# First FFN's weights made in the last pair, its neighbours' masks and statistics moved, third group of keys rotated on DVE, rows normalised with one SBUF tensor

**Trace summary.** One profiled execution on the slowest core, in us unless ns is written; L12 is line 12 of the kernel. 1 busy time (PEld: TensorE's weight loads), 2 busy tenths in 40 slices (PEclk: granted clock), 3 DMA queues, 4 the chain that ended last, 5 costly groups with the idle time before them and its releaser, 6 DMA issues.

```text
span 798.5 us, 24209 instructions
## 1 busy us (share of the span) xinstructions
PE 715.7 (90%) x9208; PEld 583.9 (73%) x9208; DVE 571.6 (72%) x1597; ACT 414.7 (52%) x879; POOL 428.1 (54%) x494
## 2 busy tenths in 40 slices
PE   2598999999999999999999989999999999867565
PEld 2377878888887888888788868888888888644343
DVE  4566656876786687678668746667676766679996
ACT  2244345444454544445454434656566666448887
POOL 2664535755574575557457544555555555335540
PEclk9799789999999999999999999999999999979989
DMA  9300000000000000000000000000000000000001
GB/s 263 83 10 10 2 10 10 2 8 8 8 0 8 8 0 8 8 8 0 8 0 0 4 8 6 10 11 5 8 4 8 4 8 0 2 1 14 27 26 41
DMA packets 23388, 12.91 MB, mean 16 GB/s; under 512 B 6272, under 2 KB 22480, under 8 KB 23344
## 3 DMA queue, kind: packets, MB, share of 16 engines
q1 hardware_dynamic: 22528, 11.96, 5.5%
q10 hardware_dynamic: 816, 0.36, 0.2%
HBM read 10.21 MB, written 2.10 MB: 15 GB/s over the span
## 4 chain that ended last, share of the span: by engine, by line
PE 36%; POOL 25%; issue 23%; DVE 11%; ACT 2%; POOLq 1%; DVEq 0%; ACTq 0%
POOL a_turned L549 8%; POOL a_qr L550 7%; POOL a_k_turned L558 6%; PE bank L1537 5%; PE bank L1570 4%; POOL a_kr L559 3%; PE bank L1555 2%; PE bank L1513 2%; PE bank L935 2%; DVE f_h_max L1764 1%; PE bank L955 1%; PE bank L1601 1%; PE bank L975 1%; PE bank L1494 1%; PE bank L867 1%
## 5 line engine op out<-in xcount | busy, mean ns | idle before, releaser
L549 POOL TENSOR_TENSOR a_turned<-a_turned,a_rope 128x512 f32<-128x512 f32 x64 | 81.9, 1280 | 175.4 <-DVE a_turned L631 175.4
L786 ACT ACTIVATE a_probs<-bank 77x512 f32<-77x512 f32 x128 | 71.0, 592 | 66.9 <-PE bank L939 66.2
L767 ACT COPY a_vs<-bank 77x512 f32<-77x512 f32 x64 | 37.3, 583 | 105.2 <-PE bank L869 105.2
L628 DVE TENSOR_TENSOR a_straight<-bank,a_rope 128x512 f32<-128x512 f32 x64 | 44.0, 688 | 62.6 <-PE bank L869 58.5
L550 POOL TENSOR_TENSOR a_qr<-a_straight,a_turned 128x512 f32<-128x512 f32 x64 | 82.4, 1287 | 5.0
L656 DVE TENSOR_REDUCE a_am<-bank 128x6 bf16<-128x462 f32 (+1 forms) x96 | 50.3, 580 | 34.4 <-PE bank L913 34.4
L935 PE MATMUL bank<-a_qr,a_kr 64*77 64x128 f32 x1024 | 71.3, 279 | 2.2 <-ACT a_probs L786 0.6
L955 PE MATMUL bank<-a_vs,a_probs 77*64 77x65 f32 x2048 | 69.0, 226 | 3.5 <-DVE f_lora_aT L159 2.0
L955 PEld LDWEIGHTS bank<-a_vs,a_probs 77*64 77x64 f32 x2048 | 64.5, 141 | 7.5 <-issue 3.9
L935 PEld LDWEIGHTS bank<-a_qr,a_kr 64*77 64x77 f32 x1024 | 56.5, 145 | 16.7 <-ACT a_fold L781 8.5
L975 PE MATMUL bank<-a_wo,a_oTn 128*128 128x128 f32 x512 | 64.0, 278 | 0.0
(11 more groups left out here) (254 smaller groups left out, 1922.1 us busy)
## 6 DMA issues: line engine op xcount, KB each, us to landing
out<-x_all SPq DMA_DIRECT2D x8, 256.0 KB, 2.3
x_all<-in_x_dram SPq DMA_DIRECT2D x7, 256.0 KB, 5.3
a_ctx_in<-in_ctx SPq DMA_DIRECT2D x16, 77.0 KB
a_mask_in<-in_mask SPq DMA_DIRECT2D x16, 77.0 KB
a_wv<-in_ctx SPq DMA_DIRECT2D x16, 77.0 KB
a_wq<-in_Wq SPq DMA_DIRECT2D x1, 512.0 KB, 4.7
a_wk<-in_Wk SPq DMA_DIRECT2D x1, 512.0 KB, 6.4
a_wv<-in_Wv SPq DMA_DIRECT2D x1, 512.0 KB, 7.6
```

The lines of the kernel that those rows point to most:

```text
L549: steps.link(nc.gpsimd.tensor_tensor(tv, tv, rope[:, 1:2, :].broadcast_to([128, 4, S]), ALU.mult))
L628: steps.did(nc.vector.tensor_tensor(straight[k % 3][:].rearrange("p (n s) -> p n s", s=S), pv.rearrange("p (n s) -> p n s", s=S), rope[:, ...
L786: nc.scalar.activation(probs[:, 4 * g:4 * g + 4, :], ps[ST_BANK[g]][0:KL, :].rearrange("p (h s) -> p h s", s=S), ACT.Exp).then_inc(s_free[ ...
```

**Timings so far.**

| what | value |
|---|---|
| median of three runs | 795.41 us (794.9 to 795.66) |
| profiled execution: its time, its span | 800.38 us, 798.5 us |
| busy share of the span: PE, DVE, POOL, ACT | 90%, 72%, 54%, 52% |
| PE busy, 106 to 440 us (pairs 2 to 13) | 324.60 of 334 us, granted clock 1.00 |
| PE busy, 76 to 80 us (pair 1) | 2.00 of 4 us, clock 1.00 |
| PE busy, 80 to 88 us (pair 1) | 8.00 of 8 us, clock 0.57 |
| PE busy, 96 to 104 us (pair 1) | 7.65 of 8 us, clock 0.59 |
| PE busy, 464 to 472 us (end of pair 14) | 6.54 of 8 us, clock 0.79 |

**Reference program.**

```python
x = x + L0_xattn(layernorm(x), ctx, mask)          # 16 heads of 64, rotary positions on Q and K
x = x + L0_ffn(layernorm(x), kernel, bias, a, b)   # int4-quantised kernel, plus a low-rank product
x = x + L1_xattn(layernorm(x), ctx, mask1)         # 16 heads of 8
x = x + L1_ffn(layernorm(x), w_gate, w_up, w_down) # x is [32, 128, 128], ctx is [32, 77, 128]

def rope(x):
    x1, x2 = (x[..., 0::2], x[..., 1::2])
    return jnp.stack([x1 * cos - x2 * sin, x1 * sin + x2 * cos], axis=-1).reshape(x.shape)

def L0_ffn(x, kernel, bias, a, b):
    scale = jnp.max(jnp.abs(kernel)) / 7.0
    w = jnp.clip(jnp.round(kernel / scale), -8.0, 7.0) * scale
    return x @ w + bias + (x @ a) @ b
```

**Modification.** The quantisation of the first FFN's weights and their low-rank product go from pair 1 to the last pair, in bank 0 of the projections, with one semaphore for both transposes. The masks and first statistics of the second attention go from slot 0 of pair 14 to its slot 1. The third group of keys is rotated whole on DVE, partly in place in PSUM, and GpSimd rotates two groups; ScalarE's third cast waits for the bank to be freed. Rows are normalised by `tensor_scalar` with per-partition scalars where `scalar_tensor_tensor` read a broadcast one, and their scale is made in two operations. The variance's epsilon comes as an immediate (in four places; one is shown).

```diff
@@ -137,41 +137,42 @@
         self.nc, self.t = nc, t
         self.w_max, self.step, self.inverse = sb("w_max", [D, 1], F32), sb("step", [D, 2], F32), sb("inverse", [D, 1], F32)
         self.lora_aT = sb("lora_aT", [16, D], F32)
-        self.row_max, self.max_turned, self.max_read, self.lora_turned, self.lora_sbuf, self.lora_done, self.ready = (
+        self.row_max, self.turned, self.lora_sbuf, self.lora_done, self.ready = (
             ctx.enter_context(nc.semaphore("f0_" + n))
-            for n in ("row_max", "max_turned", "max_read", "lora_turned", "lora_sbuf", "lora_done", "w_ready"))
+            for n in ("row_max", "turned", "lora_sbuf", "lora_done", "w_ready"))
     def row_maxima(self, dve):
         dve.wait_ge(self.t["later_in"], self.t["later_all"])
         self.nc.vector.tensor_reduce(self.w_max[:], self.t["f0"]["w"][:], AX, ALU.max,
                                      apply_absolute_value=True).then_inc(self.row_max, 1)
-    def quantise(self, dve, steps, lora_bank, max_bank):
+    def quantise(self, dve, steps, bank):
         vector, w, step = self.nc.vector, self.t["f0"]["w"], self.step
-        dve.wait_ge(self.max_turned, 1)
-        steps.link(vector.tensor_reduce(step[:, 0:1], max_bank[:, 0:D], AX, ALU.max))
+        dve.wait_ge(self.turned, 1)
+        steps.did(vector.tensor_reduce(step[:, 0:1], bank[:, 0:D], AX, ALU.max))
+        vector.tensor_copy(self.lora_aT[:], bank[0:16, D:2 * D]).then_inc(self.lora_sbuf, 1)
+        steps.wait()
         steps.link(vector.tensor_scalar(step[:, 1:2], step[:, 0:1], 1.0 / 7.0, None, ALU.mult))
         steps.link(vector.reciprocal(self.inverse[:], step[:, 1:2]))
         steps.link(vector.tensor_scalar(w[:], w[:], self.inverse[:, 0:1], MAGIC, ALU.mult, ALU.add))
         steps.link(vector.tensor_scalar(w[:], w[:], MAGIC, 7.0, ALU.subtract, ALU.min))
-        steps.link(vector.tensor_scalar(w[:], w[:], -8.0, step[:, 1:2], ALU.max, ALU.mult))
-        dve.wait_ge(self.lora_turned, 1)
-        vector.tensor_copy(self.lora_aT[:], lora_bank[0:16, 0:D]).then_inc(self.lora_sbuf, 1)
-
-    def add_lora(self, dve, lora_bank):
+        steps.did(vector.tensor_scalar(w[:], w[:], -8.0, step[:, 1:2], ALU.max, ALU.mult))
+
+    def add_lora(self, dve, steps, bank):
         w = self.t["f0"]["w"]
+        steps.wait()
         dve.wait_ge(self.lora_done, 1)
-        self.nc.vector.tensor_tensor(w[:], lora_bank[:, D:2 * D], w[:], ALU.add).then_inc(self.ready, 1)
-
-    def turn(self, pe, lora_bank, max_bank):
+        self.nc.vector.tensor_tensor(w[:], bank[:, 2 * D:3 * D], w[:], ALU.add).then_inc(self.ready, 1)
+
+    def turn(self, pe, bank):
         tensor, ident = self.nc.tensor, self.t["ident"]
         pe.wait_ge(self.row_max, 1)
-        tensor.transpose(max_bank[:, 0:D], self.w_max[:].broadcast_to([D, D]), ident[:]).then_inc(self.max_turned, 1)
-        tensor.transpose(lora_bank[0:16, 0:D], self.t["f0"]["lora_a"][:], ident[:]).then_inc(self.lora_turned, 1)
-
-    def lora(self, pe, lora_bank):
+        tensor.transpose(bank[:, 0:D], self.w_max[:].broadcast_to([D, D]), ident[:])
+        tensor.transpose(bank[0:16, D:2 * D], self.t["f0"]["lora_a"][:], ident[:]).then_inc(self.turned, 1)
+
+    def lora(self, pe, bank):
         pe.wait_ge(self.lora_sbuf, 1)
-        self.nc.tensor.matmul(lora_bank[:, D:2 * D], self.lora_aT[:], self.t["f0"]["lora_b"][:], start=True,
+        self.nc.tensor.matmul(bank[:, 2 * D:3 * D], self.lora_aT[:], self.t["f0"]["lora_b"][:], start=True,
                               stop=True).then_inc(self.lora_done, 1)
...
@@ -564,7 +565,7 @@
             rope_turn(0, 0, k)
             if k == 1:
                 pre(1)
-        for k in range(3):
+        for k in range(2):
             rope_keys(0, 0, k)
         def slot(b, p, P, j, more):
...
@@ -574,13 +575,13 @@
                         rope_turn(p + 1, 1 - P, k)
                 if more_pre(p):
                     pre(p + 2)
+            elif more:
+                for k in range(2):
+                    rope_keys(p + 1, 1 - P, k)
                 if pair(p, PAIRS - 2):
                     t["start"].deviation(pool, 0)
-            elif more:
-                for k in range(3):
-                    rope_keys(p + 1, 1 - P, k)
-
-        pairs_loop(pool, slot, steps, 14)
+
+        pairs_loop(pool, slot, steps, 12)
     def vector(dve, second):
         steps = Steps(dve, dve_step)
...
@@ -599,15 +600,18 @@
             for j in range(2):
                 steps.did(nc.vector.bn_aggr(mv[:, j, :], st6[:, j, :]))
             steps.wait()
-            nc.vector.tensor_tensor(var[:], mv[:, :, 1], var[:], ALU.add).then_inc(stats_ready, 1)
+            nc.vector.tensor_scalar(var[:], mv[:, :, 1], EPS, None, ALU.add).then_inc(stats_ready, 1)
         def normalised_rows(p):
             steps.wait()
             dve.wait_ge(rstd_ready, p + 1)
-            steps.link(nc.vector.scalar_tensor_tensor(scale[:], kept[:], -1.0, rstd[:], ALU.is_ge, ALU.mult))
             for j in range(2):
-                last = nc.vector.scalar_tensor_tensor(xhat[:, j, :], x[:, 2 * p + j, :], mv[:, j, 0:1],
-                                                      scale[:, j:j + 1].broadcast_to([S, D]), ALU.subtract, ALU.mult)
+                steps.did(nc.vector.tensor_scalar(scale[:, j:j + 1], kept[:, j:j + 1], -1.0, rstd[:, j:j + 1],
+                                                  ALU.is_ge, ALU.mult))
+            steps.wait()
+            for j in range(2):
+                last = nc.vector.tensor_scalar(xhat[:, j, :], x[:, 2 * p + j, :], mv[:, j, 0:1], scale[:, j:j + 1],
+                                               ALU.subtract, ALU.mult)
                 if j == 0:
                     steps.did(last)
             last.then_inc(xhat_ready, 1)
...
@@ -636,13 +640,31 @@
             bk, n = T[0], 2 * (hi - lo)
             dve.wait_ge(a_full[bk], a_count(p, T) + 1)
-            dve.wait_ge(k_roped, 3 * p + max(k - 1, 0))
+            dve.wait_ge(k_roped, 2 * p)
             pv = pa[bk][:, 0:n * KL]
             sv = k_straight[k % 2][:, 0:n * KL].rearrange("p (n s) -> p n s", s=KL)
             steps.did(nc.vector.tensor_tensor(sv, pv.rearrange("p (n s) -> p n s", s=KL),
                                               rope[:, 2:3, 0:KL].broadcast_to([128, n, KL]), ALU.mult))
             nc.vector.stream_shuffle(k_turned[k % 2][:, 0:n * KL], pv,
                                      mask=[lane ^ 1 for lane in range(32)]).then_inc(a_free[bk], 1)
+
+        def rope_last_keys(p, P):
+            T, (lo, hi) = K_TASK[2], K_GROUPS[2]
+            bk, n = T[0], 2 * (hi - lo)
+            dve.wait_ge(a_full[bk], a_count(p, T) + 1)
+
+            dve.wait_ge(k_roped, 2 * p + 1)
+            pv = pa[bk][:, 0:n * KL]
+            view = lambda a: a[:, 0:n * KL].rearrange("p (n s) -> p n s", s=KL)
+            steps.link(nc.vector.tensor_tensor(view(k_turned[0]), view(pa[bk]),
+                                               rope[:, 3:4, 0:KL].broadcast_to([128, n, KL]), ALU.mult))
+            steps.did(nc.vector.tensor_tensor(view(pa[bk]), view(pa[bk]),
+                                              rope[:, 2:3, 0:KL].broadcast_to([128, n, KL]), ALU.mult))
+
+            steps.link(nc.vector.stream_shuffle(k_straight[0][:, 0:n * KL], k_turned[0][:, 0:n * KL],
+                                                mask=[lane ^ 1 for lane in range(32)]))
+            nc.vector.tensor_tensor(kr[P][:, lo:hi, :, :].rearrange("p t j s -> p (t j s)"), pv,
+                                    k_straight[0][:, 0:n * KL], ALU.subtract).then_inc(a_free[bk], 1)
         def maxima(b, P, j):
             for m in range(3):
...
@@ -691,10 +713,10 @@
         for k in range(2, Q_GROUPS):
             rope_queries(0, 0, k)
         masks(1, 1)
-        for k in range(3):
-            rope_keys(0, 0, k)
-            if k == 0:
-                normalised_rows(1)
+        rope_keys(0, 0, 0)
+        normalised_rows(1)
+        rope_keys(0, 0, 1)
+        rope_last_keys(0, 0)
         maxima(0, 0, 0)
         split_turned(1, 1)
...
@@ -703,18 +725,18 @@
         def slot(b, p, P, j, more):
             first = isinstance(b, int) and b == 0
             if j == 0:
-                if pair(p, 1):
-                    t["ffn_weights"].row_maxima(dve)
                 if last_pair(p):
+                    t["start"].rows(dve, steps, 0)
+                    t["ffn_weights"].quantise(dve, steps, pa[0])
                     next(second)
                 if more:
                     rope_queries(p + 1, 1 - P, 0)
                     rope_queries(p + 1, 1 - P, 1)
                 maxima(b + 1, P, 1)
+                if last_pair(p):
+                    t["ffn_weights"].add_lora(dve, steps, pa[0])
                 if not first:
                     residual(b - 1)
-                if pair(p, 1):
-                    t["ffn_weights"].quantise(dve, steps, po[1], po[0])
                 if last_pair(p):
                     next(second)
```

(36 more changed lines are left out.)

**Forecast.** TensorE was taken to bound the first attention. Terms 9.2 + 9.3 + 3.0 + 1 - 1 = 21.5 us off 795.4 gave 773.9 us; as a little may hide, 774.5 us was predicted, between 770 and 782 us.

**Effect.** The kernel now needs 2.5% less time.

The kernel after takes 775.86 us (median of 4 runs, 775.11 to 777.36) against 795.15 us (median of 4, 794.75 to 795.66). The ratio is 0.9754, 95% interval 0.9733 to 0.9774: 19.6 us less, 18.0 to 21.2 by the interval. Two single executions among the experiments, 1020.03 us (quantisation moved alone) and 1326.98 us (shorter rows alone), lie far above all the others in a slower state and enter no ratio.

What follows compares the result with a forecast made beforehand.

Steps and rivals of the forecast that it cites:

- 0.6 us were taken back: Whole forecast: the terms' sum gives 773.9 us; a little may hide behind the next wait, so 774.5 us.
- pair 1's quantisation: Pair 1: without TensorE's stops of 2.0 and 1.5 us, its excess of 9.3 us should go whole.
- pair 14's part: Pair 14: masks and statistics moved behind the maxima free 2.3 us, with its wait 3.0 us.
- the wait for the cast: Steady pairs: TensorE's score maxima wait for ScalarE's third key cast; removing it saves 0.66 us in 14 pairs, 9.2 us.
- the loss behind pair 14: Last pair: the quantisation goes into idle DVE time, with three small TensorE operations; 1 us lost.
- Shorter rows: DVE's row normalisation: with one SBUF tensor, rows and scale take about 1 us, 1.8 us less.
- The third group would be cast 1.3 us earlier: Third key group: rotated in four DVE operations, its cast comes about 1.3 us earlier, behind the second group's cast.
- The forecast's chain: Ahead of the third cast: DVE normalises rows, then rotates the third group, then GpSimd finishes it.
- The way to slower that was named: DVE operations delay the residual; values matmuls stop 1.5 us in 14 pairs, clock falls: about 843 us; slower 0.03.
- The start: Start of the kernel: the first keys of all should come about 1 us earlier.

**Why the forecast came out, and which of its steps did not.**

**The main cause.** TensorE sets the pace of the first attention, and it waited in every pair for the third group of keys. Rotating that group on DVE and shortening the row normalisation, together and without the rest of the change, took 795.68 to 782.70 us, ratio 0.9826 (0.9794 to 0.9858), about 13 of the 19.3 us. A pair went from 27.90 to 27.08 us. Neither of the two alone brought this: with the shorter rows alone a pair took 27.88 us, with the third group on DVE alone 27.97 us. Moving the quantisation alone gave 4.2 us (2.6 to 5.9), moving the masks and statistics alone 4.7 us (2.9 to 6.5), of which the trace shows 1.9 us in pair 14. The parts' medians add up to 20.8 us; two groups of runs of the unchanged kernel differed by 1.4 us (795.10 and 796.50 us).

**The total.** Forecast were 774.5 us, between 770 and 782; measured 775.86 us. That it lies 1.4 us off is in part luck. The terms added up to 21.5 us, of which 0.6 us were taken back, and set against a second profile of the kernel before, which ran at that kernel's median time, they missed by far more than the total: pair 1's quantisation was 4.9 us too large, pair 14's part 1.1 us too large, the wait for the cast 1.7 us too small, the loss behind pair 14 0.7 us too large. The profiles differ by 17.8 us in all, the medians by 19.3 us, as the profiled execution of after was 1.5 us above its median.

**The wait for the cast: mechanism right, size too small.** It was taken as 0.66 us a pair, 9.2 us in 14 pairs, from the idle time that the trace lists. The start-to-start distance of the two matmuls around it fell from 1.04 to 0.23 us, 0.81 us a pair. Pairs 2 to 13 gave 9.9 us, pair 1 gave 0.8 us besides its excess (27.90 to 27.07 us) and pair 0 gave 0.2 us, about 11 us together. The idle time is counted from a modelled end of the matmul ahead and leaves a part out.

**Shorter rows: half of what was reckoned.** Rows and scale were to take about 1 us, 1.8 us less; they take 1.85 us, 0.96 us less (2.81 before). The 0.29 us taken for one operation (78.28 us) came from a moment at which GpSimd was idle, between 77.93 and 80.80 us; beside its key products one takes 0.35 to 1.22 us, 0.78 us on average. The same is seen on the variance of two columns. In the kernel after, with one SBUF tensor, it took 0.69 us and ended at 408.29 us, just behind GpSimd's product (406.99 + 1.27 = 408.26 us); in the kernel before, with two SBUF tensors, it took 0.69 us too and ended with the same product (427.93 and 426.64 + 1.28 = 427.92 us), and 0.16 us in the last pair, where GpSimd was idle. First the timeline of the kernel after, then two rows of the kernel before:

```profile
406.99 1.27 POOL L550 TENSOR_TENSOR a_turned<-a_turned,a_rope 128x512 f32<-128x512 f32 x1 [0.74 <-DVE a_turned L635]
407.60 0.69 DVE L603 TENSOR_SCALAR a_var<-a_mv 128x2 f32<-128x2 f32 x1
```

```profile
427.24 0.69 DVE L602 TENSOR_TENSOR a_var<-a_mv,a_var 128x2 f32<-128x2 f32 x1
...
480.10 0.16 DVE L219 TENSOR_TENSOR s_var<-s_mv,s_var 128x2 f32<-128x2 f32 x1
```

The Trainium skill, SBUF — State Buffer, section "Who interferes with whom", says that `tensor_scalar` can also take the port pair shared with GpSimd, and that one of the two then waits. The traces agree: the variance by `tensor_scalar` took 0.69 us and ended with GpSimd's product.

**The third group would be cast 1.3 us earlier: near, but only by both parts.** Its cast ended 0.91 us behind the start of the last matmul of the values' projection before (436.74 against 435.83 us), and ends 0.29 us ahead of it now (415.90 against 416.19 us), 1.2 us earlier. The forecast's chain ran through the normalised rows, DVE's part of the third group and GpSimd's. The rows were not what held it up: DVE was done with the third group at 434.31 us, and GpSimd had the second group until 434.59 us. So with the shorter rows alone a pair stayed at 27.88 us. With the third group on DVE alone the wait for the cast went, but a pair took 27.97 us: the residual behind it came late, and the values matmuls stopped 0.67 us in each pair for it. The way to slower that was named, a late residual, is therefore real, but smaller: 0.67 us instead of 1.5 us a pair, which used up what the cast no longer cost. With shorter rows too, 0.96 us off, no steady pair has that stop. The clock did not fall behind it in the trace: from 106 to 430 us it was 1.00, with eleven such stops. That kernel took 799.36 against 795.68 us; its longer steady pairs account for 1.0 us of the 3.7 us, and a stop in the last pair for 0.9 us. The rest stays open.

**Pair 1 loses 9.3 us: too large.** This step failed. It read the excess of one profiled execution as fixed. In a second profile of the same kernel pair 1 took 32.34 instead of 37.23 us, an excess of 4.4 us over 27.9, and moving the quantisation alone brought 4.2 us, not 9. The stops come in every execution, the first of 2.0 us each time and the second of 0.65 to 2.18 us (1.53 and 1.16 us in the two profiles of the same kernel); whether the clock falls behind them differs. In six profiles of five kernels with the stop of 2.0 us the clock over 80 to 88 us was 0.57, 0.79, 0.66, 0.84, 0.79 and 1.00, and behind the second stop it fell in one of six (0.59). Without the stops it was 1.00 (two profiles). Where it stayed at 1.00 in spite of them, pair 1 still took 4.6 us more than a steady one (31.72 against 27.08 us, quantisation in pair 1, shorter rows and third group on DVE), which is about what moving the quantisation alone brought. TensorE's levels are 1.2 and 2.4 GHz, so 0.57 is mostly the lower one and 1.00 the upper one. The Trainium skill, TensorE: Matmul & The Clock Gate, Part 1, calls the number of slow matmuls at the start of a kernel run-variable. The two profiles of the same kernel agree, with clocks of 0.54 and 0.67 over 32 to 40 us, and they vary in mid-kernel too, 0.57 and 0.79 over 80 to 88 us.

**Pair 14: 3.0 us forecast, 1.9 us found.** The same mistake: a clock of 0.79 over 464 to 472 us in the first profile was counted in, and the second one had 1.00 there. Of four profiles with a wait of 1.4 to 1.5 us at this place, the clock fell behind it in two. Pair 14 went from 29.10 to 27.23 us.

**The last pair: 1 us lost by forecast, about 0.6 us found.** The first matmul with the quantised weights starts 8.90 us behind the start of the last pair before (471.06 us) and 9.47 us behind it after (447.60 us); with the quantisation moved alone it is 9.47 us too.

```profile
479.96 0.68 PE L1601 MATMUL bank<-f_w,a_wv 128*128 128x128 f32 x4 [0.63 <-ACT a_wv L1428]
```

```profile
455.53 0.48 PE L175 MATMUL bank<-f_lora_b,f_lora_aT 16*128 16x128 f32 x2
...
457.07 0.68 PE L1621 MATMUL bank<-f_w,a_wv 128*128 128x128 f32 x4 [0.63 <-ACT a_wv L1448]
```

TensorE's wait there is as long as before, 0.63 us. Of its three new operations the two transposes stand in time in which it waited before (that wait went from 0.55 to 0.33 us), and the low-rank product is what moved the rest by 0.56 us; DVE's part of the quantisation made nothing late. The stretch from the start of the last pair to the end says less: it went from 327.59 (327.44 in the first profile) to 327.90 us, and kernels that leave the last pair as it was had 327.58 and 329.13 us.

**The start: 1 us forecast, 0.9 us found** (38.91 to 38.06 us).

**What to carry to other kernels.**

When two engines hand work on in turns, shortening one of them shows nothing until the other stops being the last to arrive, and moving work can make its new owner late for its next duty: try the parts alone and together, and look for the wait that replaces the one removed. How far a clock falls behind a stop differed from execution to execution here: take the stop from the trace, the clock's part from several profiles, and compare the profiled time with the median first (800.38 against 795.4 us said here that the profile held some 5 us too much). To size a wait of TensorE, take the distance from start to start, with and without it, rather than the idle time.

**What was not expected of the hardware.**

A DVE operation with one SBUF tensor beside a working GpSimd takes longer than alone: 128x128 took 0.78 us on average (0.35 to 1.22) against 0.29 us, and a 128x2 one 0.69 us. Replacing two SBUF tensors by one brought 1.25 to 0.78 us for the rows and nothing for the variance. And stops of 2.0 us left the clock of TensorE at 1.00 over the window behind them in one profile of six, at 0.57 in another.
